# Attention's values products: key chunks outermost over eight heads

### What does this kernel compute?

```python
k = concatenate([mem_k, k]); v = concatenate([mem_v, v])     # 32 + 256 keys
dots = einsum('bhij,hk->bkij', q @ k.T * SCALE, pre)          # heads mixed
dots = where(causal, -max, dots)
dots = where(dots < 64th largest of the row, -max, dots)
attn = einsum('bhij,hk->bkij', softmax(dots), post)           # heads mixed again
out  = einsum('bhij,bhjd->bhid', attn, v)                     # the values products
```

### Which lines change?

The loop over key chunks becomes the outer one, over the four pairs of heads that share a bank. The call for an even group index does nothing after its waits, and the call for the odd one, which follows it directly, does all eight heads. The flag that starts a bank is set only on the first pair's first chunk (c = 0). The linear attention layer stays as it is.

```diff
+                if n % 2 == 0:
+                    return
                 parts = key_chunks(WI[half])
-                for pair in range(2 * n, 2 * n + 2):
-                    c = pair % 4
-                    for k, (j, m) in enumerate(parts):
+                for k, (j, m) in enumerate(parts):
+                    for pair in range(2 * n - 2, 2 * n + 2):
+                        c = pair % 4
                         for lo in (0, DH):
                             h = 2 * pair + lo // DH
                             last = nc.tensor.matmul(side_bank[b][lo:lo + DH, c * P:(c + 1) * P],
                                                     v[base(k):base(k) + m, k, h * DH:(h + 1) * DH],
                                                     pT[half][k][base(k):base(k) + m, h, :],
-                                                    start=(k == 0), stop=(k == len(parts) - 1))
-                if n % 2 == 1:
-                    last.then_inc(s_full[b], 1)
+                                                    start=(k == 0 and c == 0), stop=(k == len(parts) - 1),
+                                                    skip_group_check=True)
+                last.then_inc(s_full[b], 1)
```

### What did one profiled run look like?

The page is one execution under the profiler, slowest core; times in us unless marked ns, Lnnn a source line. Parts: engine busy times, 40 slices in busy tenths (PEclk is TensorE's granted clock), DMA queues, the critical chain, the costliest instruction groups (busy, mean ns, idle before and its releaser), DMA issues. The chain is left out here.

```text
span 4465.0 us, 85565 instructions
## 1 busy us (share of the span) xinstructions
PE 3692.5 (83%) x19770; PEld 2589.7 (58%) x19770; DVE 3814.2 (85%) x22142; ACT 2195.2 (49%) x7604; POOL 2541.6 (57%) x4867
## 2 busy tenths in 40 slices
PE   4888888888888888888888888888888857989688
PEld 3556555655665565555556555555555536844477
DVE  4999999999999999999999999999999932259522
ACT  2554554555455555555555555555555513335132
POOL 2766776677567766776776677667676712000210
PEclk7887886788678888888888888788788858989599
DMA  3111111111111111111111111111111110000000
GB/s 83 29 29 23 32 27 22 25 32 27 21 26 32 28 27 29 27 27 27 27 27 27 27 27 29 26 29 28 23 29 29 22 41 1 1 1 1 1 1 20
DMA packets 176156, 109.98 MB, mean 25 GB/s; under 512 B 74275, under 2 KB 172710, under 8 KB 175654
## 3 DMA queue, kind: packets, MB, share of 16 engines
q1 hardware_dynamic: 175654, 104.51, 12.0%
HBM read 16.39 MB, written 2.10 MB: 4 GB/s over the span
## 5 line engine op out<-in xcount | busy, mean ns | idle before, releaser
L739 DVE MATCH_REPLACE8 left<-top,left 128x112 f32<-128x112 f32 (+17 forms) x5408 | 1447.9, 281 | 0.0
L753 DVE MAX8 top<-left 128x8 f32<-128x112 f32 (+18 forms) x5600 | 1409.5, 298 | 3.4
L669 ACT COPY pT<-bank 128x128 f32<-128x128 f32 (+11 forms) x1536 | 346.1, 265 | 942.7 <-PE bank L597 937.8
L597 PE MATMUL bank<-spost,e 128*128 128x128 f32 (+15 forms) x2816 | 586.0, 344 | 129.2 <-POOL spost L859 129.2
L857 POOL TENSOR_TENSOR rtotal<-total,minus_one 128x2 f32<-128x2 f32 x512 | 379.6, 741 | 389.7 <-ACT e_early L660 191.9
L590 PE MATMUL bank<-gathered,pre 128*128 128x40 f32 (+31 forms) x2048 | 531.7, 384 | 81.8 <-DMA gathered<-dots 51.2
L597 PEld LDWEIGHTS bank<-spost,e 128*128 128x128 f32 (+15 forms) x2816 | 392.2, 195 | 323.0 <-POOL spost L859 169.1
L842 POOL TENSOR_SCALAR below<-mixed,top 128x136 f32<-128x136 f32 (+8 forms) x576 | 562.8, 988 | 0.0
L739 DVE MATCH_VALUE_LOAD left<-top,left 128x8 f32 x5408 | 479.8, 89 | 5.0
L590 PEld LDWEIGHTS bank<-gathered,pre 128*128 128x128 f32 x2048 | 373.1, 223 | 189.5 <-issue 94.2
L859 POOL TENSOR_SCALAR spost<-post,rtotal 128x128 f32<-128x128 f32 x1024 | 395.6, 396 | 117.2 <-PE bank L597 70.9
(11 more groups left out here) (193 smaller groups left out, 7056.2 us busy)
## 6 DMA issues: line engine op xcount, KB each, us to landing
gathered<-dots SPq DMA_DIRECT2D x32, 144.0 KB
gathered<-dots SPq DMA_DIRECT2D x32, 140.0 KB
gathered<-dots SPq DMA_DIRECT2D x32, 136.0 KB
gathered<-dots SPq DMA_DIRECT2D x32, 132.0 KB
v<-in_mem_v SPq DMA_DIRECT2D x32, 128.0 KB, 2.2
gathered<-dots SPq DMA_DIRECT2D x32, 128.0 KB
ew<-in_ew SPq DMA_DIRECT2D x16, 256.0 KB
gathered<-dots SPq DMA_DIRECT2D x32, 124.0 KB
```

The costliest lines, as they stand in the source:

```text
L597: last = nc.tensor.matmul(post_bank[n % 2][base(k):base(k) + m, k * P:(k + 1) * P], powers(n)[:, j:j + m], spost[:, n % 2, :], start=True, ...
L669: last = act.copy(pT[half][k][rows, :, at:at + ROWS], post_bank[n % 2][rows, k * P:(k + 1) * P].rearrange("p (h i) -> p h i", i=ROWS))
L739: at[n] = link(dve.match_replace(to, top[:, n % TOPS, r - 8:r], remaining(n, r - 8), TAKEN))
L753: found = dve.max(top[:, n % TOPS, r:r + 8], remaining(n, r))
```

### How fast was the old version?

| | us |
|---|---|
| median of 3 runs (4447.51 to 4464.79) | 4461.21 |
| profiled execution, its own time | 4466.74 |
| span of the profile | 4465.0 |
| PE busy | 3692.5 |
| DVE busy | 3814.2 |
| ScalarE busy | 2195.2 |
| Pool busy | 2541.6 |

### Did it help?

The kernel now needs 1.2% less time.

| | before | after |
|---|---|---|
| median, us | 4457.84 (4 runs) | 4405.99 (4 runs) |
| range, us | 4447.51 to 4464.79 | 4400.15 to 4408.55 |
| profiled execution / span, us | 4466.74 / 4465.0 | 4407.40 / 4405.7 |
| PE busy, us | 3692.5 | 3552.8 |
| DVE busy, us | 3814.2 | 3808.9 |

The ratio is 0.9884, 95% interval 0.9861 to 0.9907: faster by about 52 us.

What follows compares the result with a forecast made beforehand. DVE was taken to bound attention, busy 3164.97 of 3250 us. Between 16 us and 43 us of its projection waits, 25 us was taken, plus about 4 us in the first and last steps: 4432 us, range 4404 to 4460.

Steps and rivals of the forecast that it cites:

- Direction and place: Attention, where DVE is the bound: a faster PE gives back only DVE's waits, 43.4 us in 7 for the output projection.
- the predicted 29 us off: Whole kernel: 25 us from DVE's waits plus about 4 us in the first and last steps, giving 4432 us.
- a lag: Waits for the output projection: if PE's chain builds them up over several steps, 1.4 us a step, all 43 us go.
- The cost of a pass between tile heights: PE's values products: fixed 0.19 us per run at half clock, six times per eight heads, about 4.6 us a step.
- how much of each wait goes: Chain before the output projection: two second-half groups lie in it, so 2.3 us per wait, 16 us over seven.
- that clock as given: PE's products read at about half clock: some 146 us of PE work there, perhaps 100 us at the granted mix.
- The first and last steps: The first and last steps, where nothing hides PE: about 4 us saved.
- The way to a slower kernel: ScalarE and Pool set the waits; later copies shift against exponentials, DVE waits some 10 us more: 4471 us; slower 0.05.

### Why was the prediction right in kind and too small?

Direction and place were right. DVE bounds attention (3165 of 3250 us busy), and the gain came from its waits for the output projection: 75.5 us in the span before, 22.1 after, and these 53.4 us are most of the 59.3 between the two profiles. Against the predicted 29 us off, to 4432, the median fell by 52 us, to 4405.99. That this lies inside the stated range, 4404 to 4460, is in part luck: the one way that the prediction named to the whole of the waits was a lag, which the runs do not show.

**The cost of a pass between tile heights**, from 128-row to 32-row tiles or back, was read rightly: 0.19 us at half clock. After the change, at half clock, runs of sixteen start 1.90 us apart, as 16 times 0.107 and 0.19 make. With the old order and no short tiles (the rest replaced by a repeat of the first chunk), 47 instructions in a row start 0.059 us apart at full clock, so it is the change of height that costs, not the pair order. The Trainium skill, page TensorEngine Tiling (Array Packing), section Key Properties, has a rule for it: "Changing tiling mode (not just tile) drains the TensorE". The trace agrees: here each such change costs those 0.19 us.

**The step that failed is how much of each wait goes.** The prediction took 2.3 us of each of seven waits as sure, 16 us, and a lag that PE builds up over several steps as the way to all 43 us, and set 25 us between. In attention all 43.4 us of them went, and not through a lag: with the new order in the first half alone, which saves the same PE time earlier in the step, at half clock the projection of the second half still came 32.8 us after DVE's addition of the one before it (33.2 in the kernel before), and the time was unchanged (4454.72 against 4458.44 us). With the new order in the second half alone it was 4395.63, and the waits in attention were gone.

**What was left out is TensorE's clock.** The rows that priced the products stood at half clock, and the prediction took that clock as given. Before, the stretch between a step's two projections took 23.4 us at a granted clock of 0.85 and 33.2 at 0.51, and DVE needs the second one after about 26. The waits for that projection were exactly the 8 of 32 stretches at 0.50 to 0.62, the last step's among them. In one of them, once the clock had fallen to its lower level, it stayed there through all of the second half's products, although PE was busy 8.00 of 8.00 us. In the new order, from the same start, the clock was back at its upper level inside the first run of tall products (0.53 in one 8 us piece, 0.83 in the next). Work alone would have left waits: 33.2 less 2.3 is 30.9 us, still 5 us late. That is an estimate, since no run had the new order at half clock through such a stretch. The mean clock over the span hides this: at 0.818 to 0.820 runs of the kernel before took 4440.93 to 4458.44 us, and runs of the changed one at 0.819 to 0.820 took 4400.15 to 4408.55.

**The main cause, then**: in the second half's values products, running all tall tiles and then all short ones both shortens the chain before the output projection (about 23.5 us at a clock of 0.78 against 24.9 at 0.79) and lets the clock rise in it, so that the stretches at 0.50 to 0.62, and with them DVE's 43.4 us of waits in attention, are gone. Of the two, the clock is what ends the waits as far as the rows show: where the second half kept the old order and nothing was added, no stretch at 0.79 or more had a wait (24 of 32 stretches before, 27 of 32 with the new order in the first half alone). Extra tall products ahead of each group agree. In the changed kernel they gave 4352.66 us, faster, though they cost more PE work at half clock than the change saves. In the old order they also ended the stretches at 0.50 and cut the waits for the projection in attention from 43.4 to 17.2 us, but they lengthen the chain themselves, and with 53.1 us of waits for exponentials and 25.8 for the feed-forward the time rose to 4520.84. How the two parts share the 52 us was not separated, and what in the old order holds the clock down stays open, since there the clock rose with every pass between tile heights still in place.

**The first and last steps**, which the prediction put at 4 us, gave more: the first step's wait of 4.86 us is gone and the last step's fell from 27.26 to 22.1, 10 us together. **The way to a slower kernel**, more waits because the copies of finished products shift against the exponentials, had little weight: waits for the exponentials rose from 15.7 to 18.5 us, and with the new order in the second half alone they fell to 11.7.

### What carries over to other kernels?

Keep matmuls of one tile shape together: here each pass between 128-row and 32-row tiles cost 0.19 us at half clock. Where a wait comes only in some steps, look up the granted clock of the stretch before it, in those steps and in the others, before taking the clock as given. A saving off the bounding engine counts only in the chain that the wait ends, so ask which half of the work lies in that chain.

### What did the runs show of the hardware that was not expected?

The clock does not follow PE's recorded busy time. In the old order PE was busy for 8.00 of 8.00 us at half clock, while in the new order the clock came back to its upper level in products of the same number and size. With more tall products of the same kind the clock of the attention stretch went from 0.81 to 0.87, and the kernel became 53 us faster with 1560 more matmul instructions.

Of the 56.7 us between these two profiles, about 39 lie on DVE in one instruction, the one that masks the last tiles' exponentials, and in the wait before it. The rows give busy us, mean ns and idle us before it, for the changed kernel and then for it with the extra products:

```profile
L775 DVE SCALAR_TENSOR_TENSOR e<-mixed,top,e 128x280 f32<-128x280 f32 x64 | 53.3, 867 | 19.0 <-ACT e L659 18.5
```

```profile
L780 DVE SCALAR_TENSOR_TENSOR e<-mixed,top,e 128x280 f32<-128x280 f32 x64 | 33.4, 556 | 0.1
```

The 64 instructions, half of 280 columns and half of 288, took a median of 1.00 us in the one and 0.51 us in the other. The traces show what the slow ones meet: Pool's addition that masks the scores (`mixed<-mixed,below`, two inputs). In the changed kernel 45 took 0.8 us or more, and each of them overlaps it for 0.6 us or more; the 12 that do not touch it took 0.49 to 0.51 us. With the extra products 6 are slow, and the 52 that do not touch it took 0.48 to 0.62. Without short tiles, in the old order, 61 of 64 do not touch it, and their busy time is 31.1 us with 0.1 us of idle time before them. That the overlap is what slows them was not tried.

Runs of the one kernel before ranged from 4428.98 us at a mean clock of 0.826 to 4481.26 at 0.807, so the time moves with the clock without any edit.
